# An expert's second product one step later, delta one scan later, and two PSUM banks exchanged

## The diff under test

The second product of expert block m runs one step after its first product, with gelu's result in one of two buffers. Softplus writes into delta's own buffer, and VectorE forms delta after the second scan of a step, no longer after the first. The even convolution goes to bank B3, the odd to B1. The pieces of the gated output begin one step later and lie in other windows, and there is one step more at the end.

```diff
-FIRST, END = -11, 68
+FIRST, END = -11, 69
 for p_ in range(16):
     if p_ < 8:
-        a_ = 33 + 3 * p_
-        places = ((a_ - 1, 3), (a_, 1), (a_ + 1, 1), (a_ + 1, 3), (a_ + 2, 1), (a_ + 2, 3), (a_ + 3, 3))
+        a_ = 34 + 3 * p_
+        places = ((a_ - 1, 3), (a_, 0), (a_ + 1, 0), (a_ + 1, 2), (a_ + 1, 3), (a_ + 2, 2), (a_ + 2, 3))
     else:
-        a_ = 59 + p_ - 8
+        a_ = 60 + p_ - 8
         places = ((a_ - 1, 3), (a_, 0), (a_, 0), (a_, 1), (a_, 2), (a_, 3), (a_ + 1, 0))
...
-        sbuf("spl", T, F32)
...
-        sbuf("hT", 1024, BF16)
+        sbuf("hT", 2 * 1024, BF16)
...
         def pe_conv(pe, jb):
-            bank = ("B1", "B3")[sl]
+            bank = ("B3", "B1")[sl]
...
         def pe_step(pe, s):
-            m = MOE_AT.get(s)
+            m, mp = MOE_AT.get(s), MOE_AT.get(s - 1)
                     pe_idents(pe, 4 * s - 1 + w)
+                if w == 2 and jobs:
+                    pe_conv(pe, jobs[1])
                 for piece in POST.get((s, w), ()):
                     pe_post(pe, piece)
...
                     if m is not None:
                         pe_w1(pe, m)
-                    if jobs:
-                        pe_conv(pe, jobs[0])
                     if r is not None:
                         pe_ln_transpose(pe, 2 * r + 1)
                     if jobs:
+                        pe_conv(pe, jobs[0])
+                    if jobs:
                         pe_in_proj(pe, jobs[1])
                 elif w == 2:
-                    if jobs:
-                        pe_conv(pe, jobs[1])
-                    if m is not None:
-                        pe_w2(pe, m, 0)
+                    if mp is not None:
+                        pe_w2(pe, mp, 0)
                 else:
-                    if m is not None:
-                        pe_w2(pe, m, 1)
+                    if mp is not None:
+                        pe_w2(pe, mp, 1)
...
         def act_softplus(act, k):
+            if k >= 2:
+                act.wait_ge(*at("ex", 4 * (k - 2) + 3))
+                act.wait_ge(*at("u", k - 2))
+            spl = sb["delta"][:, (k % 2) * T:(k % 2 + 1) * T]
...
         def act_gelu(act, m):
-            if m:
-                act.wait_ge(*at("w2", m - 1, 1))
+            if m >= 2:
+                act.wait_ge(*at("w2", m - 2, 1))
...
         def dve_step(dve, s):
-                if q == 0 and 0 <= s + 1 < NS:
+                if q == 1 and 0 <= s + 1 < NS:
                     dve_delta(dve, s + 1)
```

More of the change, by code:

```diff
@@ L469, in sp_step @@
                              ).then_inc(*up16("yst%d" % (k % 2), k))
-            if s - 1 in MOE_AT:
-                m = MOE_AT[s - 1]
+            if s - 2 in MOE_AT:
+                m = MOE_AT[s - 2]
                 for h in range(2):
@@ L480, in sp_step @@
                                  ).then_inc(*up16("yos%d" % h, m))
-            if s in MOE_AT and JOBS[MOE_AT[s]][0] == "sh":
-                m = MOE_AT[s]
+            if JOBS[MOE_AT.get(s - 1, -1)][0] == "sh":
+                m = MOE_AT[s - 1]
                 if m and JOBS[m - 1][0] == "ex":
@@ L548, in sp_step @@
                 sp_x_rows(sp, 2 * r + 1)
-            if s == 31:
+            if s == 32:
                 sp_post_first(sp, 0)
                 sp_ysh(sp, 0, 0)
-            if s == 59:
+            if s == 60:
                 sp_wout(sp, 8, 1)
@@ L805, in pe_w2 @@
                     op = mm(pe, pr[:, half * 512:(half + 1) * 512],
-                            sb["hT"][:, kc * 256 + h * 128:kc * 256 + (h + 1) * 128],
+                            sb["hT"][:, (m % 2) * 1024 + kc * 256 + h * 128:(m % 2) * 1024 + kc * 256 + (h + 1) * 128],
                             sb["w2"][:, kc * 1024 + half * 512:kc * 1024 + (half + 1) * 512],
@@ L930, in act_softplus @@
             act.wait_ge(*at("dt", k))
-            act.activation(sb["spl"][:, :], ps["B1"][:, :], AF.Relu, scale=-1.0,
+            if k >= 2:
+                act.wait_ge(*at("ex", 4 * (k - 2) + 3))
+                act.wait_ge(*at("u", k - 2))
+            spl = sb["delta"][:, (k % 2) * T:(k % 2 + 1) * T]
+            act.activation(spl, ps["B1"][:, :], AF.Relu, scale=-1.0,
                            bias=sb["dtr30"][:, k % 8:k % 8 + 1]).then_inc(*up("rl", k))
             act.wait_ge(*at("rl", k))
-            act.activation(sb["spl"][:, :], sb["spl"][:, :], AF.Exp, scale=-1.0, bias=30.0
+            act.activation(spl, spl, AF.Exp, scale=-1.0, bias=30.0
                            ).then_inc(*up("er", k))
             act.wait_ge(*at("er", k))
-            act.activation(sb["spl"][:, :], sb["spl"][:, :], AF.Ln, bias=1.0).then_inc(*up("ln", k))
+            act.activation(spl, spl, AF.Ln, bias=1.0).then_inc(*up("ln", k))
         def act_in_proj(act, jb):
@@ L959, in act_conv @@
             c, j = divmod(jb, 16)
-            bank = ("B1", "B3")[jb % 2]
+            bank = ("B3", "B1")[jb % 2]
             if j < 8:
@@ L1026, in act_gelu @@
             act.wait_ge(*at("w1", m))
-            if m:
-                act.wait_ge(*at("w2", m - 1, 1))
+            if m >= 2:
+                act.wait_ge(*at("w2", m - 2, 1))
             else:
                 act.wait_ge(*at("b2", 3))
-            act.activation(sb["hT"][:, :], pair_of[("gel", m)][:, :], AF.Gelu).then_inc(*up("gel", m))
+            act.activation(sb["hT"][:, (m % 2) * 1024:(m % 2 + 1) * 1024], pair_of[("gel", m)][:, :], AF.Gelu).then_inc(*up("gel", m))
         def act_logits(act, r):
@@ L1116, in act_step @@
                 act_exps(act, 4 * s + 4)
-            if m is not None:
-                act_yo(act, m, 0)
+            if mp is not None:
+                act_yo(act, mp, 0)
             if 0 <= s + 1 < NS:
                 act_exps(act, 4 * s + 5)
-            if m is not None:
-                act_yo(act, m, 1)
+            if mp is not None:
+                act_yo(act, mp, 1)
             if r is not None:
@@ L1172, in dve_delta @@
             dve.wait_ge(*at("ln", k))
-            if k >= 2:
-                dve.wait_ge(*at("ex", 4 * (k - 2) + 3))
-                dve.wait_ge(*at("u", k - 2))
             dve.scalar_tensor_tensor(sb["delta"][:, (k % 2) * T:(k % 2 + 1) * T], ps["B1"][:, :],
-                                     sb["dtb"][:, k % 8:k % 8 + 1], sb["spl"][:, :], ALU.add, ALU.max
+                                     sb["dtb"][:, k % 8:k % 8 + 1], sb["delta"][:, (k % 2) * T:(k % 2 + 1) * T],
+                                     ALU.add, ALU.max
                                      ).then_inc(*up("dl", k))
@@ L1486, in dve_bias_parts @@
                     o = (part[0:rows, k * cols:(k + 1) * cols] if nm == "b1" else
-                         (part[0:1, k * 1024:(k + 1) * 1024] if k < 2 else sb["hT"][0:1, :]))
+                         (part[0:1, k * 1024:(k + 1) * 1024] if k < 2 else sb["hT"][0:1, 0:1024]))
                     if k:
@@ L1654, in gp_step @@
             late = list(LATE_AT.get(s, ()))
-            m, m1 = MOE_AT.get(s), MOE_AT.get(s + 1)
-            if m is not None and JOBS[m][0] == "ex":
-                gp_block_w2(gp, m)
+            mp, m1 = MOE_AT.get(s - 1), MOE_AT.get(s + 1)
+            if mp is not None and JOBS[mp][0] == "ex":
+                gp_block_w2(gp, mp)
             for w in range(4):
@@ L1707, in program_gp @@
                 gp.wait_ge(*at("split_bs2", k, 0))
-                src = sb["xsr"][0:1, k * 1024:(k + 1) * 1024] if k < 2 else sb["hT"][0:1, :]
+                src = sb["xsr"][0:1, k * 1024:(k + 1) * 1024] if k < 2 else sb["hT"][0:1, 0:1024]
                 gp.dma_start(out=sb["b2x"][8 + k:9 + k, :], in_=src).then_inc(*up16("b2", k + 1))
```

## What the kernel has to compute

```python
xn = layernorm(x)                                   # x: 8 x 4096 x 1024
# recurrent branch
xz = xn @ in_proj_w.T                               # 1024 -> 2048, split into x, z
x, z = silu(dwconv4(x)), silu(dwconv4(z))           # depthwise, 4 taps
dtr, Bm, Cm = split(x @ x_proj_w.T, [64, 16, 16])
delta = softplus(dtr @ dt_proj_w.T + dt_proj_b)
h = exp(delta * A) * h + (delta * x) * Bm           # scan over time, 16 states a channel
y = sum_n(h * Cm) + D * x
s = concat(y, z) @ out_proj_w.T
# mixture of experts: 8 experts, top 2, and one shared
h_e = gelu(xn @ W1[e] + b1[e]); y_e = h_e @ W2[e] + b2[e]
f = sum_top2(gate_e * y_e) + shared(xn)
out = x + s * silu(f)
```

## Where the time went without the edit

| what | before |
|---|---|
| median of 3 runs | 2770.97 us (2748.21 to 2785.12) |
| the profiled execution | 2763.29 us, span 2761.7 us |
| spans of the 8 cores | 2703.2 to 2761.7 us |
| VectorE (DVE) busy | 2079.5 us, 75% |
| TensorE (PE) busy | 1780.2 us, 64% |
| ScalarE (ACT) busy | 1551.2 us, 56% |
| idle of DVE before delta (L1176), all steps | 199.6 us, 192.7 of it until ACT's softplus (L937) |
| idle of PE before the out-projection into PA | 96.2 us, 77.4 of it until its weights landed |

### One profiled run, no edit

One profiled execution on the slowest core, in us unless ns is written; L12 is line 12 of the kernel. 1 busy time (PEld: TensorE's weight loads), 2 busy tenths in 40 slices (PEclk: granted clock), 3 DMA queues, 4 the chain that ended last, 5 costly groups with the idle time before them and its releaser, 6 DMA issues.

```text
span 2761.7 us, 35615 instructions; the slowest of 8 cores (2703.2 to 2761.7 us)
## 1 busy us (share of the span) xinstructions
PE 1780.2 (64%) x10204; PEld 930.0 (34%) x10204; DVE 2079.5 (75%) x1738; ACT 1551.2 (56%) x2353; POOL 1214.0 (44%) x899
## 2 busy tenths in 40 slices
PE   1353555555666677766776887788667886647665
PEld 1121222222332333333332443444333443324344
DVE  5412989897999899989998887688767887758710
ACT  2133555545665778768877676576656765734300
POOL 1333323223375466556623555356543563243521
PEclk9776787777888999989998898899988998967788
DMA  8989565557752544465464467665766758637777
GB/s 254 268 251 275 171 182 151 163 140 220 217 176 95 199 165 133 158 187 161 148 214 126 151 210 223 204 212 185 231 199 206 224 170 240 182 110 227 221 228 231
DMA packets 241831, 532.35 MB, mean 193 GB/s; under 512 B 23280, under 2 KB 130843, under 8 KB 220908
## 3 DMA queue, kind: packets, MB, share of 16 engines
q1 hardware_dynamic: 189820, 311.77, 36.3%
q0 software_dynamic: 50528, 217.91, 27.4%
q10 hardware_dynamic: 1296, 0.41, 0.1%
HBM read 418.13 MB, written 112.49 MB: 192 GB/s over the span
## 4 chain that ended last, share of the span: by engine, by line
PE 28%; DVE 20%; ACT 18%; issue 15%; DMA 13%; SPq 3%; POOL 1%; ACTq 1%; DVEq 1%; POOLq 0%
DVE P L1160 11%; PE B L597 9%; PE PB L597 9%; PE PA L597 9%; ACT dA L919 5%; DMA wo<-d_wout 3%; ACT L973 2%; DVE P L1168 2%; DMA Cb<-d_bc 2%; ACT L1031 2%; DMA w<-d_wout 2%; ACT xst L1022 1%; DVE bnst L1192 1%; ACT zt L973 1%; ACT L919 1%
## 5 line engine op out<-in xcount | busy, mean ns | idle before, releaser
L1160 DVE TENSOR_TENSOR_SCAN P<-dA,P 128x2057 bf16<-128x2057 f32 x256 | 1142.2, 4462 | 59.6 <-ACT dA L919 59.0
L919 ACT ACTIVATE dA<-delta,A_neg 128x512 f32<-128x512 f32 x1024 | 654.6, 716 | 13.7 <-DVE P L1160 12.9
L1539 POOL COPY cz<-P 128x8 bf16<-128x8 bf16 x112 | 129.5, 1156 | 720.9 <-DVE P L1160 720.9
L597 PE MATMUL B<-P,ident 128*128 128x512 bf16 x1024 | 313.0, 435 | 155.3 <-DVE P L1168 152.3
L1517 POOL DMA_INDIRECT w<-d_w,widx x92 | 322.0, 3500 | 166.4 <-PE PB L597 88.9
L1149 DVE TENSOR_TENSOR P<-u,Bb 128x2048 bf16<-128x2048 bf16 x256 | 309.9, 1210 | 39.7 <-DMA Bb<-d_bc 39.7
L1168 DVE TENSOR_TENSOR P<-P,Cb 128x2048 bf16<-128x2048 bf16 x256 | 314.7, 1229 | 5.8 <-DMA Cb<-d_bc 5.7
L950 ACT ACTIVATE xzh<-B 128x512 bf16<-128x512 f32 x128 | 75.5, 590 | 391.0 <-PE B L597 391.0
L597 PE MATMUL B<-xnt,win 128*128 128x512 bf16 x960 | 271.7, 433 | 11.9 <-ACT xpr L988 10.9
L597 PEld LDWEIGHTS B<-P,ident 128*128 128x128 bf16 x1024 | 101.5, 108 | 302.5 <-issue 237.5
L1176 DVE SCALAR_TENSOR_TENSOR delta<-B,dtb,spl 128x512 f32<-128x512 f32 x64 | 48.0, 750 | 199.6 <-ACT spl L937 192.7
(11 more groups left out here) (219 smaller groups left out, 3054.7 us busy)
## 6 DMA issues: line engine op xcount, KB each, us to landing
wo<-d_wout SPq DMA_DIRECT2D x48, 1024.0 KB
wo<-w_w POOLq DMA_DIRECT2D x64, 512.0 KB
win<-d_win SPq DMA_DIRECT2D x120, 256.0 KB
d_ys<-yo SPq DMA_DIRECT2D x92, 256.0 KB
d_w<-ys POOLq DMA_DIRECT2D x64, 256.0 KB
Bb<-d_bc SPq DMA_DIRECT2D x32, 512.0 KB, 10.6
Cb<-d_bc SPq DMA_DIRECT2D x32, 512.0 KB
ov_c<-d_yz SPq DMA_DIRECT2D x32, 512.0 KB
```

The costliest lines, as they stand in the source:

```text
L597: return pe.matmul(out, lhsT, rhs, start=first, stop=end, skip_group_check=True)
L919: op = act.activation(sb["dA"][:, (Q % 3) * QW + n * SEG + 2:(Q % 3) * QW + (n + 1) * SEG], sb["delta"][:, (s % 2) * T:(s % 2 + 1) * T], A ...
L1160: dve.tensor_tensor_scan(P, sb["dA"][:, (Q % 3) * QW:(Q % 3) * QW + QN], P, 0.0, ALU.mult, ALU.add).then_inc(*up("sc", Q))
L1539: gp.tensor_copy(view(sb["cz"], Q % 32 * 10 + 1, [[10, 2], [2, 4]]), view(sb["P"], (Q % 4) * QW + SEG, [[QW, 2], [SEG, 4]])).then_inc(*up( ...
```

## A guess before measuring

VectorE was taken as the limit between 1200 and 1500 us, with 176 us idle from 1500 to 2300 us; -70 - 20 - 15 + 25 + 28 = -52 us gave 2719 us, between 2650 and 2785 us.

## Timing with the edit

New time over old: 1.0305, so slower.

The changed kernel takes 2840.2 us (median of 4 runs, 2835.1 to 2858.1); the kernel before took 2762.0 us beside it (4 runs). The ratio is 1.0305, with a 95% interval of 1.0257 to 1.0353: slower by 3%. Some executions run some per cent longer throughout, with a lower granted clock on the cores of one die or both; they are left out of every median and ratio from here on. The profiled execution took 2836.35 us, with spans of 2781.4 to 2834.8 us.

What follows compares the result with a forecast made beforehand.

Steps and rivals of the forecast that it cites:

- 105 us off for delta: Waits of VectorE before delta vanish or shrink once a scan window of about 6.6 us passes between its copy and delta.
- 25 us on for the closer windows: Pieces s of one block in neighbouring windows share one weight buffer; TensorE waits for 1 MB: 25 us on VectorE's path.
- 28 us on for the end: Output pieces begin a step later; one more block falls behind the last scan, the step it leaves gets shorter: plus 28 us.
- 70, 20 and 15 in the three kinds of steps: Delta's gain: 70 of 176 us idle beside output pieces (1500 to 2300 us), 20 in early steps, 15 in steady ones.
- mere slack: Second product one step later takes gelu out of TensorE's way, mostly buying slack for an engine that isn't the limit; no size.
- The way to the other side that the prediction named as its strongest: TensorE, awaiting out-projection weights, holds back identity sums and softplus; delta's wait moves behind the second scan; about 2800 us.

## Looking back

### Why the prediction was wrong

The forecast was 2719 us, 52 us faster; the kernel became 3% slower, 2840.2 us beside 2762.0 us. The change has four parts, and runs that differ by one of them split the 90 us by which the mean span of the cores grew. From step 0 to 63 of the scans, the later second product, with the output pieces one step later, took 22 us off; the exchanged banks of the two convolutions put 46 us on; the later delta took 40 us off; the closer windows of the output pieces (the parts of the gated output that are laid beside the scans) put 67 us on. Behind the scans 34 us were added, and 5 us ahead of them. The forecast had 105 us off for delta, 25 us on for the closer windows, 28 us on for the end, and nothing for the banks.

**The main cause: the closer windows of the output pieces.** With these alone put back (delta, banks and second product as in the changed kernel) the ratio to the kernel before fell from 1.0305 to 1.0106, and steps 34 to 57, which have the pieces of the first eight blocks beside them, took 865 us instead of 932 (mean of the cores). The forecast named a cost here, neighbouring out-projections that wait for one weight buffer, and put 25 us on it; the closer windows cost 67 us. The wait that it named is not what grew: TensorE waited for these weights for 78 us in those steps with the closer windows and for 72 us with the old ones, though 15 times instead of 8. VectorE's wait for the out-projection's result grew from 21 to 99 us. With only the four out-projections of a block put back the steps took 894 us, so 38 of the 67 us are theirs. The other 29 us lie in the two pieces that combine the experts' rows and were moved one window ahead, to which the forecast gave no price. Their mechanism is open; two things that went with them are ScalarE's wait for the transposed rows (15 us with only the out-projections put back, 0.1 us with all pieces put back) and TensorE's time at the lower granted clock (238 and 201 us).

How a piece holds up the step is read from TensorE and ScalarE around one pair. TensorE in the changed kernel:

```profile
1859.43 6.55 PE L596 MATMUL PA<-wo,ov_c 128*128 128x256 bf16 x32 [4.52 <-DMA wo<-d_wout]
1865.91 0.28 PE L599 MATMUL B<-ident,gfb 128*8 128x128 bf16 x2
1866.12 1.90 PE L596 MATMUL PB<-w,hT 128*128 128x512 bf16 x7
```

ScalarE in the same stretch:

```profile
1856.96 2.54 ACT L918 ACTIVATE dA<-delta,A_neg 128x512 f32<-128x512 f32 x4
1868.17 1.02 ACT L1063 ACTIVATE yo<-PB 128x1024 bf16<-128x1024 f32 x1 [8.67 <-PE PB L596]
1869.09 2.54 ACT L918 ACTIVATE dA<-delta,A_neg 128x512 f32<-128x512 f32 x4
```

The second out-projection waits 4.52 us for its weights, runs for 6.55 us (the granted clock was 0.55 from 1859.5 to 1866.0; the first of the pair, right behind other products, took 3.65 us from 1848.67), and holds back the second product; ScalarE waits 8.67 us for that and only then computes the exponentials of the next window. VectorE waits 2.86 us for the out-projection itself, ahead of its product at 1866.16, and 1.78 us for the softplus that ScalarE then does late. What was counted as slack of TensorE was no slack: its order is what ScalarE and VectorE run by. When the second product was put ahead of the pieces, ScalarE's wait for it fell from 184 to 30 us in a stretch of 1060 us, and steps 34 to 57 still took 907 us: the sum of the states was late instead, and VectorE's wait for the out-projection stayed, at 105.5 us where it was 99. A second weight buffer with the closer windows was not tried, so how much of the 38 us is the wait for weights and how much the place in TensorE's order stays open.

**Delta's 105 us (70, 20 and 15 in the three kinds of steps).** This is the step of the forecast that failed by most. The wait before delta did vanish as forecast, from 193 to 41 us; the error is to take that wait for a cost of its own. It was where ScalarE's lateness showed. With the pieces in their old windows and nothing but delta's place changed, 166 us of wait went away before delta, and 97 us came back before the scans, which need ScalarE's exponentials, and 22 us before the product by B (mean of the cores). What was left as gain is 40 us from step 0 to 63: 17.5 in steps 34 to 57, where 70 were forecast, 11 in steps 0 to 9, where 20 were, and 16 in steps 58 to 63; in steps 10 to 32, where 15 us were forecast, it cost 5 us, give or take 3. By the medians of whole runs it is 26 us (2802.6 to 2776.6 us). Beside the closer pieces steps 34 to 57 gain nothing from it (932.4 and 932.1 us).

**The exchanged banks, no term of the sum.** They are the price of moving delta, since softplus's input holds its bank one scan longer. With delta behind the first scan and the pieces in the old windows, putting the banks back, and with them the convolutions' old place in TensorE's order, took 2802.6 us to 2767.2 us: 35 us by the medians, 46 us by the stages, no less than the later delta earns. The two together bring nothing: with both the ratio to the kernel before is 1.0106 (0.9993 to 1.0219), with neither 1.0071 (1.0026 to 1.0116). In steps 0 to 9, where the layer norm's transposes need the same bank, it is 29 us: the convolution waits for ScalarE's copy of the second transposes, and the in-projection behind it starts 3.6 us later.

**The end, +28 us.** This term was right, in kind and nearly in size. With banks, delta and windows all put back and the pieces one step later, one more block falls behind the scans and the end from step 58 takes 25 us longer. In the changed kernel 13 us are left of it, since the later delta makes steps 58 to 63 shorter by 16 us.

**The second product one step later.** Forecast as mere slack; with all else put back, but with the output pieces still one step later, the kernel took 2767.2 us beside 2748.5 us, 0.7% above before (interval 0.3 to 1.2%). By stages, steps 10 to 57 take 17 us less than before, in part because the pieces begin a step later, and the end takes 25 us more. So there was something to gain in the steps, and the later end took it back.

The way to the other side that the prediction named as its strongest came nearest: TensorE, held by the out-projection in its own order, holds back what stands behind it. But delta's wait didn't move behind the second scan, it turned into other waits; and its 2800 us had no term for the banks.

### What to carry to other kernels

A wait on the limiting engine shows who was late, and not that the place where it waits is the cost; when the consumer was moved back here, most of the wait moved with it (166 us gone, 40 us gained). Before work is packed closer on an engine with slack, look at what stands behind it in that engine's own order and who runs by that; here one out-projection that waited 4.5 us for its weights kept ScalarE waiting for 8.7 us. A longer life of one PSUM tile has to be priced at the tenants that must move out, in every stage of the kernel and not in the one looked at.

### What was not expected of the hardware

In steps 17 to 32, which have neither norm nor output pieces, the changed kernel takes between 27.9 and 31.0 us for nearly the same work (core 6; only 23 and 31, the last steps of their chunks, take 36.8 and 35.8 us). TensorE in step 26 (27.9 us), first expert product:

```profile
1276.17 0.27 PE L596 MATMUL PB<-ones,b1t 3*128 3x256 bf16 x1 [1.30 <-ACT xst L1025]
1276.36 1.05 PE L596 MATMUL PB<-xst,w 128*128 128x256 bf16 x8
```

and in step 29 (31.0 us):

```profile
1361.60 1.01 PE L599 MATMUL B<-ident,xsr 128*128 128x128 bf16 x8 [6.74 <-ACT xst L1025]
1362.40 1.91 PE L596 MATMUL B<-P,ident 128*128 128x512 bf16 x4
1364.97 0.36 PE L596 MATMUL PA<-ones,b1t 3*128 3x256 bf16 x1 [0.66 <-ACT xst L1025]
1365.27 1.89 PE L596 MATMUL PA<-xst,w 128*128 128x256 bf16 x8
```

The same eight matmuls take 1.05 and 1.89 us. The granted clock was 1.00 from 1276 to 1281 us and 0.50 from 1365.0 to 1369.5 us, TensorE's two levels (2.4 and 1.2 GHz); in step 29 TensorE had stood idle for 6.74 us just before. The Trainium skill (TensorE: Matmul & The Clock Gate, Part 1: The HAM clock gate) says that the clock is gated to half when the engine has been idle; these rows agree. What is new is where the idleness falls. TensorE's one long wait comes ahead of the first expert product, whose four parts then take 7.3 us instead of 4.9 (starts 1364.97 to 1372.26, and 1276.17 to 1281.03); ScalarE has to wait for the in-projection that stands behind it (7.71 us, until 1374.98). Step 30 has the same length by another way: its expert product runs at 1.05 us again, and a wait of 7.66 us ahead of the in-projection leaves that at 3.57 us for eight matmuls instead of 1.90. With delta behind the first scan again, steps 10 to 32 took 724 us instead of 735, and TensorE stood at the lower clock for 181 us of them instead of 218 (mean of the cores); that the clock is the cause of this was not tried apart.
